# An attention and FFN kernel: x spread over more steps, W2 blocks scaled in two parts and beside gate and up, down's first operands in gate and up's last step

## What was changed

The second half's x: each batch of a pair is loaded in a phase of its own with a semaphore of its own, `x_work` has eight phases instead of seven, and the four transposes of a pair go to four phases (the last pair's to three). W2: twelve blocks instead of seven are handled beside gate and up, in every second step of its second half, and most of them are scaled in two parts, one in a step and the other in the next; the ten left come at every second item of down. In down, the low part of the next item's W2 operand is made ahead of a block's scaling. The high parts of down's first two items are made in the last step of gate and up, and the low part of its first W2 operand there too; the end tile's silu goes to `t3` and `t2` instead of `t1`, and `c12` of a half's first tile and `t3` and `c22` of step 0 are moved forward.

```diff
         res_out = [sem("res_out0"), sem("res_out1")]
-        pair_in = sem("pair_in")
+        pair_in = [sem("pair_in0"), sem("pair_in1")]
...
         s_bn2, s_mv2, s_ln2, s_rstd2, s_nb2, s_x2 = (sem(n) for n in ("s_bn2", "s_mv2", "s_ln2", "s_rstd2", "s_nb2", "s_x2"))
...
-        EARLY = 7
+        EARLY = 12
...
             found = [(n + 2, m) for m in range(1 if is_end(n + 2) else 2) if n + 2 < NS]
-            if n > NT and n < NS - 2 and (n - NT) % 4 == 3:
-                found.insert(1, (n - NT) // 4)
+            if n > NT and n < NS - 2 and n % 2:
+                found.insert(1, (n - NT) // 2)
             if n >= NS - 2:
...
             return found
...
-        BLOCK_AT = {3 * i // 2: name for i, name in enumerate(range(EARLY, 2 * DUOS))}
+        BLOCK_AT = {2 * i: name for i, name in enumerate(range(DUOS, 2 * DUOS))}
+
...
-            return [(NP + r, n - at) for r, at in enumerate(PAIR_AT) if 0 <= n - at <= 6 and n < NT]
+            return [(NP + r, n - at) for r, at in enumerate(PAIR_AT) if 0 <= n - at <= 7 and n < NT]
+
+        def turns_of(n, late):
+
+            found = []
+            for p, phase in x_work(n):
+                if p < PAIRS - 1:
+                    at = {4: "a"} if late else {5: "b", 6: "c", 7: "d"}
+                else:
+                    at = {4: "a", 5: "c"} if late else {5: "b", 6: "d"}
+                if phase in at:
+                    found.append((p, at[phase]))
+            return found
         PART_OF = {SECOND: (0, 0), THIRD: (1, 0), SEVENTH: (1, 1), FOURTH: (0, 1)}
...
-            def load_pair(p):
+            def load_batch(p, odd):
...
                     sp.wait_ge(s_xlo[part], p)
-                for odd in range(2):
-                    dst = xc_of[1][:, 2 * odd:2 * odd + 2, :].rearrange("p j l -> p (j l)")
-                    sp.dma_start(dst, x_res[2 * p + odd]).then_inc(pair_in, 16)
+                dst = xc_of[1][:, 2 * odd:2 * odd + 2, :].rearrange("p j l -> p (j l)")
+                sp.dma_start(dst, x_res[2 * p + odd]).then_inc(pair_in[odd], 16)
...
                 j, count = X_PARTS[part]
...
                         keep_residual(B - 1)
-                    for p, phase in x_work(n):
-                        if at == 0 and phase in (5, 6):
-                            turn_x(p, "bd"[phase - 5])
+                    if at == 0:
+                        for p, part in turns_of(n, late=False):
+                            turn_x(p, part)
                 if 1 <= n < NS - 1:
...
                     load_first((n - NT) // 2)
+                for p, part in turns_of(n, late=True):
+                    turn_x(p, part)
                 for p, phase in x_work(n):
-                    if phase in (4, 5):
-                        turn_x(p, "ac"[phase - 4])
-                for p, phase in x_work(n):
-                    if phase == 0:
-                        load_pair(p)
+                    if phase in (0, 1):
+                        load_batch(p, phase)
...
             load_ctx(0)
...
                 turn_w(name)
-                if name == DUOS - 1:
+                if name == DUOS + 3:
                     store_h(NS - 2)
...
                 if name == 2 * DUOS - 3:
...
-                    act.wait_ge(pair_in, 32)
+                    act.wait_ge(pair_in[0], 16)
                 nc.scalar.activation(x_rounded(p, part, 0), x_sources(p, part), ACT.Copy).then_inc(s_xhi[part], 1)
             def copy_proj(n):
...
                 act.wait_ge(s_p[1], whole(n))
-                if first(n) and n > 0:
-                    act.wait_ge(s_h[1], n)
-                elif n > 0:
+                if n > 0:
                     act.wait_ge(s_c12, whole(n - 1))
...
             def silu_end(n, t):
+
                 act.wait_ge(s_end[t], ends(n))
-                if t == 0:
-                    act.wait_ge(s_c12, whole(n))
-                else:
-                    act.wait_ge(s_h[0], n + 1)
-                nc.scalar.activation(t1[0:LAST], e_ps[t][LAST:P, :], ACT.Silu, scale=a_scale[LAST:P, 0:1]).then_inc(s_silu[t], 1)
+                act.wait_ge(s_h[1 - t], n)
+                nc.scalar.activation((t3, t2)[t][0:LAST], e_ps[t][LAST:P, :], ACT.Silu, scale=a_scale[LAST:P, 0:1]).then_inc(s_silu[t], 1)
...
                     for t in range(2):
+                        if n == NS - 1:
+                            t_high(t)
+                            w2_high(t)
                         silu_end(n, t)
...
                     silu_0(n)
...
                     load_t(q + 2)
-                t_high(q)
-                w2_high(q)
+                if q >= 2:
+                    t_high(q)
+                    w2_high(q)
                 if q == DUOS:
...
                         keep_p1(u)
...
                 else:
-                    dve.wait_ge(pair_in, 32 * (p - NP + 1))
+                    dve.wait_ge(pair_in[o], 16 * (p - NP + 1))
                     src = [xc_of[1][:, 2 * o + hf, :] for hf in range(2)]
...
                 for hf in range(2):
...
-            def scale_2(name):
+            def scale_2(name, tiles=(0, 1)):
...
                     dve.wait_ge(s_end[1], d + 1)
-                for t in range(2):
+                for t in tiles:
                     cols = slice(t * HALF, (t + 1) * HALF)
...
                                     ((quads[d][:, t, j, :], "c m r"), (turned[:, g % 2, cols], "m r c"), (sc[:, g % 2, cols], "m r c")))
...
                                                               op0=ALU.add, op1=ALU.mult)
-                last.then_inc(s_w, 1)
+                if 1 in tiles:
+                    last.then_inc(s_w, 1)
...
                 after(dve, s_h[0], n)
+                if first(n):
+                    after(dve, s_h[1], n)
                 nc.vector.tensor_tensor(t2, b_ps(n)[:, :], t1, ALU.add).then_inc(s_t2, 1)
...
                 after(dve, s_h[1], n)
+                if first(n):
+                    after(dve, s_h[0], n)
                 nc.vector.tensor_tensor(t3, b_ps(n)[:, :], t1, ALU.add).then_inc(s_t3, 1)
             def add_c22(n):
...
                 nc.vector.scalar_tensor_tensor(out=staged[0:LAST, n % 2, t, :], in0=e_ps[t][0:LAST, :], scalar=h_scale[0:LAST, 0:1],
-                                               in1=t1[0:LAST], op0=ALU.mult, op1=ALU.mult).then_inc(s_h[t], 1)
+                                               in1=(t3, t2)[t][0:LAST], op0=ALU.mult, op1=ALU.mult).then_inc(s_h[t], 1)
...
                 follows = not first(n)
-                if follows:
+                if follows and n > 1:
                     add_t3(n - 1)
...
                 if n > 0:
+                    for name in blocks_of(n - 1):
+                        if name in range(DUOS) and n < NS - 1:
+                            scale_2(name, tiles=(1,))
                     unpack(place_of[names[0]])
+                    if first(n - 1):
+                        add_c12(n - 1)
                     if n + 1 < NS and not is_end(n + 1):
...
                         combine_w(n + 1)
-                if follows:
+                if follows and not first(n - 1):
                     add_c12(n - 1)
...
                     unpack(place_of[names[1]])
...
                         add_t2(n)
+                if n == NS - 1:
+                    w2_low(0)
                 if is_end(n):
-                    for t in range(2):
-                        make_h_end(n, t)
+                    make_h_end(n, 0)
+                if is_end(n):
+                    make_h_end(n, 1)
+                if n == 0:
+                    add_t3(n)
+                    add_c22(n)
                 if n + 2 < NS:
...
                 for name in names:
-                    if name in range(DUOS):
-                        scale_2(name)
+                    if name in range(DUOS) and n < NS - 1:
+                        scale_2(name, tiles=(0,) if n < NS - 2 else (0, 1))
                 for p, at in x_work(n):
...
                         stats_2(2 * p + at - 1)
...
                 step(n)
-            w2_low(0)
-            unpack(place_of[EARLY])
             for q in range(ITEMS):
                 s, j = divmod(q, DUOS)
+                if q + 1 < ITEMS and q < 2 * DUOS:
+                    w2_low(q + 1)
                 if q in BLOCK_AT:
...
                     if name + 1 < 2 * DUOS:
...
                         add_part(s, u)
-                if q + 1 < ITEMS:
+                if 2 * DUOS <= q < ITEMS - 1:
                     w2_low(q + 1)
...
                     if s != FIRST and j == DUOS - 1:
```

## What the kernel has to compute

```python
x = x + xattn(layernorm(x), ctx, ctx, Wq, bq, Wk, bk, Wv, bv, Wo, bo)   # B=16, D=128, L=1024, 8 heads
# attention over the D=128 rows of each batch; projections contract D
h_in = layernorm(x)
W1 = dequant_q40(w1, s1, 2752, 1024)   # 4-bit values, groups of 64 with one fp32 scale
W3 = dequant_q40(w3, s3, 2752, 1024)
W2 = dequant_q40(w2, s2, 1024, 2752)
a = einsum('bsd,hd->bsh', h_in, W1)
b = einsum('bsd,hd->bsh', h_in, W3)
out = x + einsum('bsh,dh->bsd', silu(a) * b, W2)
```

## The kernel as it stood

| | |
|---|---|
| time, median of 3 | 1466.57 us (1466.02 to 1472.71) |
| the profiled execution: own time, span | 1472.89 us, 1471.1 us |
| TensorE busy | 1394.1 us, 95% |
| VectorE busy | 1110.1 us, 75% |
| ScalarE busy | 513.3 us, 35% |
| GpSimd busy | 825.8 us, 56% |
| mean granted TensorE clock | 0.98 |

### Its profile

The page is one execution under the profiler, slowest core; times in us unless marked ns, Lnnn a source line. Parts: engine busy times, 40 slices in busy tenths (PEclk is TensorE's granted clock), DMA queues, the critical chain, the costliest instruction groups (busy, mean ns, idle before and its releaser), DMA issues. The chain is left out here.

```text
span 1471.1 us, 19971 instructions
## 1 busy us (share of the span) xinstructions
PE 1394.1 (95%) x6873; PEld 702.1 (48%) x6873; DVE 1110.1 (75%) x1731; ACT 513.3 (35%) x860; POOL 825.8 (56%) x701
## 2 busy tenths in 40 slices
PE   9999889989989999999999999999699899999998
PEld 8889754434434444334444444444244344444443
DVE  5897669878868688688888898986677695255766
ACT  5777633333323333232222222222124223333222
POOL 2567655745746647366565656664455355555553
PEclk9999999999999999999999999999899999999999
DMA  7489967695895976877778877866899753336683
GB/s 211 128 202 197 236 149 184 143 189 133 168 184 144 163 188 131 159 171 173 184 174 181 186 181 179 189 175 171 189 259 245 194 201 102 105 107 226 247 313 143
DMA packets 344004, 264.87 MB, mean 180 GB/s; under 512 B 277891, under 2 KB 290911, under 8 KB 343903
## 3 DMA queue, kind: packets, MB, share of 16 engines
q1 hardware_dynamic: 313294, 162.65, 48.3%
q10 hardware_dynamic: 30608, 100.94, 24.4%
HBM read 174.40 MB, written 46.14 MB: 150 GB/s over the span
## 5 line engine op out<-in xcount | busy, mean ns | idle before, releaser
L708 POOL TENSOR_TENSOR w<-wf,w 128x512 f16<-128x512 f32 x302 | 379.7, 1281 | 279.9 <-ACT w L908 279.9
L733 POOL TENSOR_TENSOR xT_a<-hbuf,xT_a 128x512 f16<-128x512 f32 x154 | 215.8, 1423 | 217.2 <-ACT xT_a L955 217.2
L908 ACT ACTIVATE w<-wf 128x512 f16<-128x512 f32 (+2 forms) x174 | 160.4, 941 | 436.9 <-PE bank L1172 313.7
L1280 PE MATMUL bank<-xT_a 128*128 128x512 f16 x616 | 236.8, 384 | 22.8 <-DVE xT_a L1516 22.6
L1450 DVE SCALAR_TENSOR_TENSOR wf<-turned,sc 128x512 f32<-128x512 int16 x172 | 211.8, 1271 | 52.5 <-DMA sc<-s3T 30.1
L1170 PE MATMUL bank<-xT_a,w 128*128 128x512 f16 x604 | 232.1, 384 | 17.8 <-ACT tmp L968 11.6
L1170 PE MATMUL bank<-hbuf,w 128*128 128x512 f16 x604 | 230.3, 381 | 19.4 <-DVE tmp L1535 9.4
L1281 PE MATMUL bank<-xT_a 128*128 128x512 f16 x616 | 236.4, 384 | 0.0
L1282 PE MATMUL bank<-xT_a 128*128 128x512 f16 x616 | 236.0, 383 | 0.0
L1171 PE MATMUL bank<-xT_a,w 128*128 128x512 f16 x604 | 232.2, 384 | 0.0
L1172 PE MATMUL bank<-xT_a,w 128*128 128x512 f16 x604 | 232.1, 384 | 0.0
(11 more groups left out here) (144 smaller groups left out, 1907.2 us busy)
## 6 DMA issues: line engine op xcount, KB each, us to landing
hbuf<-h_a ACTq DMA_DIRECT2D x44, 512.0 KB, 5.2
raw<-in_L_ffn_w_dram SPq DMA_DIRECT2D x84, 256.0 KB, 3.8
sc<-s1T ACTq DMA_DIRECT2D x84, 256.0 KB, 4.2
sc<-s3T ACTq DMA_DIRECT2D x84, 256.0 KB, 4.2
hbuf<-h_t ACTq DMA_DIRECT2D x33, 512.0 KB, 4.7
h_a<-hbuf SPq DMA_DIRECT2D x22, 512.0 KB, 3.1
h_b<-hbuf SPq DMA_DIRECT2D x22, 512.0 KB, 3.8
hbuf<-h_b ACTq DMA_DIRECT2D x22, 512.0 KB, 3.3
```

Source lines behind the costliest of these rows:

```text
L708: last = nc.gpsimd.tensor_tensor(w[:, j, 1, :], wf_part(part)[:, j], w[:, j, 0, :], ALU.subtract)
L733: last = nc.gpsimd.tensor_tensor(h[:, 1, tok], t_raw[:, q % 3, tok], h[:, 0, tok], ALU.subtract)
L908: nc.scalar.activation(w_part(n, part)[:, :, 0, :], wf_part(part), ACT.Copy).then_inc(s_hi[part], 1)
L1280: nc.tensor.matmul(dst, h[:, 0, tok], w[:, 0, :], start=j == 0 and not more, stop=False, skip_group_check=more)
```

## A guess before measuring

The prediction took TensorE, busy 95% of the span, to bound the kernel. Its terms summed as 1466.6 - 9 - 11 - 8 + 4 = 1443 us, with a range of 1425 to 1462 us.

## Timing with the edit

New time over old: 0.9858, so faster.

The changed kernel takes 1447.24 us (median of 4, 1445.97 to 1450.58) against 1467.77 us on the same chip (4 runs, 1466.02 to 1472.71). The ratio is 0.9858, 95% interval 0.9828 to 0.9888: 20.5 us faster.

The account below looks back on a forecast made before the run.

Parts of the forecast that it names:

- x in the first half: First half of gate and up: one x transpose per step instead of two shortens the late vector chain, minus 9 us.
- start of down: Down, 1040 to 1075 us: first operands ahead of the last silu, low part before block scaling, fewer blocks, minus 11 us.
- the other waits for W2's low part: Down after its start: the rest of the waits for W2's low part, with their slow clock, go, minus 8 us.
- five more blocks in the second half: Second half of gate and up: five more W2 blocks leave VectorE almost no slack, plus 4 us.
- the two others wait less: First half: three x pairs at 8 us would be 24, but two wait less than the one examined, so minus 9.
- takes the one late start of about 3 us away: Second half of gate and up: splitting a W2 block's scaling removes one late start of about 3 us.

## Looking back

### Why the prediction was right in sum and off in each of its terms

The prediction was 1443 us with a range of 1425 to 1462; the kernel took 1447.24 us. The direction, the engine and the places were right. Its terms, in us:

```
term                                    predicted   by the stages of the profile
x in the first half                         -9       -20.1 (steps 6, 11, 16), +2.4 (steps 10, 15), +3.1 (step 1)
start of down                              -11       -15.6
the other waits for W2's low part           -8        -2.1
five more blocks in the second half         +4       +10.5
attention (not in the prediction)            0        -5.3, not of the change
```

**The main cause** of the 20.5 us is the spread of x: each batch of x is loaded in a step of its own, and no step issues two transposes of x any more, but for one of the last pair of batches. The kernel before with this alone took 1448.97 us against 1467.32 us, and the changed kernel with this alone undone took 1464.67 us against 1467.84 us (ratio 0.9996, 0.9966 to 1.0027). In step 11 of the kernel before, a second x transpose was issued 0.7 us ahead of the two transfers that bring a weight tile's scales. The second of these landed 14.5 us after its issue, where it takes 3.9 us with no transfer of x about. VectorE waited 9.59 us for it, and t1 came 5.8 us late at TensorE. With x spread the scales took 8.2 us, VectorE waited 2.25 us and TensorE did not wait there. With the x transposes alone put back the kernel took 1460.43 us; what the loads of x add is open.

**First half, predicted -9.** The prediction had one x transpose in a step instead of two shorten VectorE's late chain. The direction was right, the size too small: I took less than half of what three slow steps cost, on the ground that "the two others wait less". The trace had all three: 26.1, 26.2 and 22.5 us for steps of 18.2. All of it, 20.1 us, was won back. Not foreseen were 3.1 us more in step 1, in every kernel with the new order of the first sums, and 2.4 us more in steps 10 and 15, where scales still land late behind an x transpose.

**Second half, predicted +4, measured +10.5.** VectorE was named rightly, the term was too small. I set its load against the length of the stretch, and it came out just full. But TensorE waits long before VectorE is full: VectorE was busy 363.6 of 415 us, 88%, and TensorE idle 27.5 us. What counts is when t1, t2 and t3 are due inside a step. VectorE in step 32 of the kernel after, where the second half of a block's scaling (L1503) stands ahead of the unpacking, the scaling of the next tile, the four combinations and c12 (L1560):

```profile
799.70 1.74 DVE L1503 SCALAR_TENSOR_TENSOR xT_a<-turned,offset,sc 128x256 f32<-128x256 int16 x2
801.28 1.38 DVE L1423 TENSOR_SCALAR nat<-raw 128x320 int16<-128x320 int16 x4
802.60 1.27 DVE L1461 SCALAR_TENSOR_TENSOR wf<-turned,sc 128x512 f32<-128x512 int16 x2
...
807.47 0.69 DVE L1560 TENSOR_TENSOR bank<-bank,tmp 128x512 f32<-128x512 f32 x1
```

And TensorE in that step:

```profile
808.90 0.39 PE L1181 MATMUL bank<-hbuf,w 128*128 128x512 f16 x1 [1.55 <-ACT tmp L977]
812.82 0.38 PE L1181 MATMUL bank<-hbuf,w 128*128 128x512 f16 x1 [1.16 <-DVE tmp L1544]
```

Eight steps are 21.0 to 21.6 us long and two 20.0 and 19.7, where a clean one takes 18.3. The prediction said that splitting a block "takes the one late start of about 3 us away"; it makes two smaller late starts of it, 1.55 and 1.16 us here. It is still worth having: with every block scaled whole the kernel took 1456.15 us, and the second half's idle time was the same within 1.1 us, while its matmuls ran 6.9 us longer at the lower clock.

**Start of down, predicted -11, measured -15.6.** Right in place, somewhat too small. It has two parts. With the first operands already made in gate and up's last step, that step takes 10.4 us instead of 16.5, in every kernel that has this part. The first eleven items went from 67.6 to 58.2 us, and that needs the smaller number of blocks in down: with fifteen blocks there they took 65.6 us, the low part being made ahead of the block in both. So part of the 10.5 us paid in the second half and part of the gain in down are one trade. It is a small gain: with the blocks put back alone the second half got 6.3 us shorter and the part of down up to item 32 9.7 us longer, and the kernel took 1452.6 us.

**The other waits for the low part, predicted -8, measured -2.1.** This step failed. I took a wait of 5.8 us near the end of down's second part for one that goes when the low part is made before the block. The wait for the low part did go (22.6 us of such waits in all became 5.3), but the same 5.8 us came back two items later, for the first sum. VectorE in that stretch of the kernel after: a block, the combinations, then the sums (L1606).

```profile
1133.55 2.06 DVE L1503 SCALAR_TENSOR_TENSOR hbuf<-turned,offset,sc 128x256 f32<-128x256 int16 x2
...
1144.46 1.64 DVE L1523 TENSOR_TENSOR xT_a<-hbuf,wf 128x512 f32<-128x512 f32 x1
1146.02 4.03 DVE L1606 SCALAR_TENSOR_TENSOR hbuf<-bank,y_scale,hbuf 128x512 f32<-128x512 f32 x6
```

```profile
1146.90 0.59 PE L1291 MATMUL bank<-xT_a 128*128 128x512 f16 x1 [5.85 <-DVE hbuf L1606]
```

VectorE is without a pause from 1133.55 us to the sums, and TensorE had arrived at item 22 at 1141.05 us. In the kernel before, TensorE came there late from its own wait, so the queue on VectorE did not show. With the last block's scaling taken out of that stretch, the wait for the sum fell to 2.5 us and the three items together by 1.0 us only.

The sum came out near because the errors cancel: with the terms as the profile has them the change is worth about 22 us.

### What to carry to other kernels

Give a slow step its full excess over a clean one, wait and clock together, and read the order of the transfers ahead of the wait: a large transpose just before a small transfer that the engines need at once is paid by all of them. Ask of each transfer when it landed, on every queue, before one is named as the cause: the one with the long issue was not it here. When work is moved onto an engine that feeds the bound one, compare the moment each of its results is due with what now stands before it, as 88% busy was enough to cost 10 us here. And before a wait is booked as gained, look at what the same engine has to do right after it: a wait that only hid the next one comes back.

### What the runs showed of the hardware

- Idle time in smaller pieces went with a higher clock. With whole blocks TensorE idled 28.6 us in the second half, eight times for about 2.2 us, and its matmuls took 394.39 us; with split blocks it idled 27.5 us, in waits mostly of 1.2 to 1.6 us, and they took 387.54 us. The granted clock there was 0.98 against 1.00, one profile of each. Over the whole span it was 0.984 to 0.989 in the eight runs with whole blocks and 0.989 to 0.994 in the four with split ones, and the medians (1456.15 and 1447.24 us) point the same way.
- A transfer of one engine's queue landed late behind a DMA transpose of another's. The second 256 KB transfer of a tile's scales, issued by ScalarE, landed after 3.9 us with no transfer of x about (step 12 of the kernel before), after 8.2 us next to one load of x, and after 13.4 and 14.5 us when it was issued about 1 us behind an x transpose of SyncE with loads of x behind it. In another step with that same order it took 7.5 us, so more than the order decides.
- The issue of a weight tile's DMA transpose took between 1.23 and 9.12 us, the latter behind an x transpose and two loads of 512 KB. From issue to landing these two took 3.1 and 15.8 us.
- The four scalings of a W2 block took 2.15 us together in one place and 5.70 us in another of the same kernel (the W2 blocks put back), with equal shapes. GpSimd, which had been idle for 6.75 us, started its next operation at 1027.58 us, after the first and before the second, and was at work through all of the second:

```profile
1022.69 2.15 DVE L1503 SCALAR_TENSOR_TENSOR xT_a<-turned,offset,sc 128x256 f32<-128x256 int16 x4
```

```profile
1027.58 2.27 POOL L744 TENSOR_TENSOR xT_a<-hbuf,xT_a 128x512 f16<-128x512 f32 x2 [6.75 <-ACT xT_a L966]
1029.81 2.99 POOL L731 TENSOR_TENSOR hbuf<-hbuf 128x512 f32<-128x512 f32 x2
1032.80 2.72 POOL L744 TENSOR_TENSOR xT_a<-hbuf,xT_a 128x512 f16<-128x512 f32 x2
```

  The Trainium skill, in "SBUF — State Buffer" under "SBUF: two separate sides", says that a VectorE operation with two SBUF inputs and a GpSimd operation that reads SBUF take one pair of ports in turn, each for its whole instruction. The 2.15 and 5.70 us agree with it; that one run does not show that the ports are the cause.
